# Folding the expert sums of a mixture-of-experts layer: a fold matmul, or transposes and a second add

## The chip, the cores and the metric

The kernel runs on one core of a Trainium2 chip. A core has a matrix engine (TensorE, PE in the profile; its weight loads are the row PEld), a vector engine (VectorE, DVE), an activation engine (ScalarE, ACT), GpSimd (POOL) and a queue engine (SyncE, SP). The metric is the device time of one execution in microseconds.

## The reference

The input is eight images of 16 x 16 tokens with 64 channels, in fp32. A self-attention layer with small projections runs within each image, then a second, unprojected attention on the normalized tokens, and last a mixture of 16 experts, two of which count for each token:

```
logits = einsum('bsd,de->bse', x, gate_w) + gate_b
top_probs, top_idx = top_k(softmax(logits), 2)      # renormalized to a sum of 1
h1 = einsum('bsd,edh->bseh', x, w1)
h2 = einsum('bsd,edh->bseh', x, w2)
hidden = silu(h1) * h2
expert_out = einsum('bseh,eho->bseo', hidden, w3)
y = einsum('bseo,bse->bso', expert_out, dispatch)   # dispatch: zero but for the two chosen experts
out = t + y
```

Here x has 64 channels, a hidden layer has 128, and every expert is computed for every token; the dispatch weight makes the unchosen ones vanish.

## The kernel before

The tokens are cut into four blocks of two images, 512 tokens each. A block goes through the two attentions (the steps of `attend`), then through 16 experts, two of which make a pair. For an expert, TensorE writes `h1` and `h2` (four matmuls of 512 columns: a high and a low part of the weights for each) to one of two pairs of PSUM banks, taken in turn; ScalarE writes the sigmoid product `sil` of `h1`; VectorE multiplies `sil` with `h2` (the function `hidden`, called "product e" below, line 769) and frees the bank with the semaphore `hid_ok`. In `pair_out` TensorE multiplies the two experts of a pair with `w3` into one PSUM bank: the even expert's 64 output channels lie in partitions 0 to 63, the odd expert's in 64 to 127, tokens along the free dimension. `weigh` on VectorE multiplies this with the dispatch weights `dd` (line 803), and GpSimd adds the eight pairs of a block up in `acc` (line 450).

So `acc` holds, for 512 tokens, an even and an odd half that are still to be added, with channels in partitions. The result must have tokens in partitions. `finish` does both: on TensorE four matmuls with `acc` as weights and the constant matrix `fold` (two identities of 64 on top of each other) give four 128 x 64 pieces in `fold_bank`, with `fold_ready` at the end; on VectorE one add of `t2` (the residual) writes `t3`, which is then stored.

The order of the work is written out by hand. `PLAN` is a list of words, and every engine walks over the same list: a word like `index2` is the step `index` of block 2, an `E` is the next expert. `walk` calls `finish(b)` when expert 8 of block b + 1 has been issued, on TensorE and on VectorE alike; pair outputs come four experts after their own experts, and on VectorE some of them one or two experts later still (`HELD`). On VectorE the words after expert 8 of block 1 are the second pair of that group, `finish(0)`, `index2` (four searches for the indices of the top experts, line 724), expert 9, `gap2`, expert 10, `route2` and so on; in block 2 `index3` stands ahead of that place, and in block 3 no such step is left. The last block is folded by a function of its own, `finish_last`.

On VectorE the helper `did` lets an instruction raise the counter `dve_step`, and `after` waits for that count, so that an operation doesn't read what the one ahead of it has not yet written.

The matmuls are recorded at line 830, the helper `mm`; transposes at their own lines (847 for `x`, 938 for `zT`, 965 for `rows`).

```
for dst, c0, ready, freed in ((h1_bank, 0, h1_ready, sil_ok), (h2_bank, H, h2_ready, hid_ok)):
    if nth(b, e) > 2:
        pe.wait_ge(freed, nth(b, e - 2))
```

Of the kernel before, what the change touches and what calls it, by code (L numbers as in the profile page):

```python
# [10 lines left out]
ALU = mybir.AluOpType  # L11
# [3 lines left out]
P = 128  # L15
# [4 lines left out]
def conv_attn_moe_kernel(nc, x, Wf, bf, Wg, bg, Wh, bh, Wo, bo, gamma, gate_w, gate_b, w1, w2, w3, out):  # L20
# [9 lines left out]
    C = x.shape[3]  # L30
# [5 lines left out]
    T = IPB * JT  # L36
# [22 lines left out]
    with ExitStack() as ctx:  # L59
        def sb(name, shape, dt=F32):  # L60
            return ctx.enter_context(nc.sbuf_tensor(name, shape, dt))
# [4 lines left out]
        def sem(name):  # L66
            return ctx.enter_context(nc.semaphore(name))


        ident = sb("ident", [P, P])  # L70
        fold = sb("fold", [P, C])
# [34 lines left out]
        tmp = sb("tmp", [P, BLOCKS, T, C])  # L106
        t2 = sb("t2", [P, BLOCKS, T, C])
# [24 lines left out]
        acc = sb("acc", [P, 2, N])  # L132
        t3 = sb("t3", [P, 2, T, C])
# [3 lines left out]
        h1_bank, h2_bank, o_bank, fold_bank, dT_bank = bank[0:2], [bank[3], bank[2]], bank[4:6], bank[6], bank[7]  # L137
# [75 lines left out]
        t3_ok = sem("t3_ok")  # L213
# [25 lines left out]
        def col(t):  # L239
            return slice(t * P, (t + 1) * P)  # L240
# [7 lines left out]
        def by_tile(ap):  # L248
            return ap.rearrange("p (t n) -> p t n", t=T)
# [30 lines left out]
        def ath(b, p):  # L280

            return b * (PAIRS - 1) + p
# [261 lines left out]
        def _(dve):  # L544
# [19 lines left out]
            for i in range(IPB):  # L564
                r = HALF * i + QUAD
                last = nc.vector.memset(wo_aug[r:r + 1, i, C:C + 1], 1.0)
# [238 lines left out]
            def finish_last():  # L805
                b = BLOCKS - 1
                dve.wait_ge(stored[b % 2], 16 * IPB * (b // 2))
                for i in range(IPB):
                    js = slice(JT * i, JT * i + JT)
                    dve.wait_ge(fold_last_ready, i + 1)  # L810
                    nc.vector.tensor_tensor(t3[:, b % 2, js], by_tile(fold_last_bank[i][:])[:, js, 0:C],
                                            t2[:, b, js], ALU.add).then_inc(t3_last_ok, 1)

            def finish(b):
                if b == BLOCKS - 1:
                    finish_last()
                    return
                dve.wait_ge(fold_ready, b + 1)
                if b >= 2:

                    dve.wait_ge(stored[b % 2], 16 * IPB * (b // 2))
                nc.vector.tensor_tensor(t3[:, b % 2], by_tile(fold_bank[:])[:, :, 0:C],
                                        t2[:, b], ALU.add).then_inc(t3_ok, 1)

            walk(attend, hidden, weigh, finish, apart=1, held=HELD)

        @block.tensor
        def _(pe):
            def mm(out_, lhsT, rhs, start, stop):
                return nc.tensor.matmul(out_, lhsT, rhs, start=start, stop=stop)  # L830
# [188 lines left out]
            def finish_last():  # L1019

                b = BLOCKS - 1
                pe.wait_ge(acc_ok, ath(b, PAIRS - 3))
                pe.wait_ge(sil_ok, nth(b, E - 2))
                for i in range(IPB):
                    for t in range(JT * i, JT * i + JT):
                        mm(fold_last_bank[i][:, t * P:t * P + C], acc[:, b % 2, col(t)], fold[:], t == JT * i, False)
                for i in range(IPB):
                    pe.wait_ge(sum_ok, i + 1)
                    for t in range(JT * i, JT * i + JT):
                        last = mm(fold_last_bank[i][:, t * P:t * P + C], sil[:, 0, col(t)], fold[:],  # L1030
                                  False, t == JT * i + JT - 1)
                    last.then_inc(fold_last_ready, 1)

            def finish(b):

                if b < 2:

                    pe.wait_ge(lg_ok, 3 + b)
                if b >= 1:

                    pe.wait_ge(t3_ok, b)

                if b == BLOCKS - 1:
                    finish_last()
                    return
                pe.wait_ge(acc_ok, ath(b, PAIRS - 1))
                for t in range(T):

                    last = mm(fold_bank[:, t * P:t * P + C], acc[:, b % 2, col(t)], fold[:], t == 0, t == T - 1)
                last.then_inc(fold_ready, 1)  # L1050

            walk(attend, expert, pair_out, finish)


# [24 lines left out]
```

## Time and profile before

| | us |
|---|---|
| median of 3 runs | 157.76 (157.65 to 158.29) |
| the profiled execution, its own time | 158.65 |
| its span, from first to last instruction | 156.8 |
| TensorE busy | 145.1 (93%) |
| VectorE busy | 121.7 (78%) |
| ScalarE busy | 70.9 (45%) |
| GpSimd busy | 57.5 (37%) |

Starts in the rows are microseconds from the start of the span. Matmuls are pipelined and their ends are modelled, so the starts of TensorE's rows tell more than their durations. The duration of a VectorE row also overlaps with the next row; how far apart two operations are is read from start to start. A bracket in a row is the time for which the engine sat idle before it, and what released it.

### The profile page before, as it was taken

What the parts mean: (1) busy time and instruction counts of PE and PEld (TensorE: products, weight loads), DVE (VectorE), ACT (ScalarE), POOL (GpSimd) and SP (SyncE); (2) the same over time, 40 slices, a digit from 0 to 9 for tenths busy, and PEclk for the clock granted to TensorE, in tenths of its full rate; (3) what the DMA queues carried; (4) which work ended last, traced back from release to release, by engine and by line L of the source; (5) the groups of instructions that cost most, each with busy time, mean ns of one, the idle gap of its engine ahead of it and who ended that gap; (6) DMA issues with size and microseconds to landing.
All of it is one profiled execution on the core that took longest, in us unless ns stands there. A gap on an engine that the chain in (4) does not pass through costs nothing.

```text
span 156.8 us, 2428 instructions
## 1 busy us (share of the span) xinstructions
PE 145.1 (93%) x748; PEld 95.3 (61%) x748; DVE 121.7 (78%) x377; ACT 70.9 (45%) x125; POOL 57.5 (37%) x55
## 2 busy tenths in 40 slices
PE   2689877999978999999999999999999999999993
PEld 1357755788856686556547566475484474484453
DVE  6565899397874989999998899786878865855683
ACT  3626866553644836416355245353343452433320
POOL 4000399023530220037467153443343454323540
PEclk9999999999999999999999999999999999999999
DMA  2236670000000004980019910797000008951001
GB/s 69 70 100 197 199 174 6 0 0 0 4 0 0 0 8 116 230 194 3 0 37 242 229 42 8 177 226 166 0 0 4 2 8 213 234 123 36 6 0 33
DMA packets 14354, 12.39 MB, mean 79 GB/s; under 512 B 3844, under 2 KB 10244, under 8 KB 14340
## 3 DMA queue, kind: packets, MB, share of 16 engines
q1 hardware_dynamic: 14036, 12.15, 32.6%
q8 instruction: 6, 0.10, 0.3%
q10 hardware_dynamic: 304, 0.07, 0.2%
q14 instruction: 8, 0.07, 0.1%
HBM read 11.56 MB, written 0.66 MB: 78 GB/s over the span
## 4 chain that ended last, share of the span: by engine, by line
PE 82%; DVE 9%; SPq 2%; ACT 2%; issue 2%; DMA 1%; DVEq 0%
PE bank L830 79%; DVE neg_max L646 3%; SPq L343 1%; DMA bias_row<-in_L_conv_bg_dram 1%; DVE ks L625 1%; SPq L349 1%; PE bank L938 1%; DVE sil L781 1%; DVE zs L704 1%; PE bank L912 1%; DVE v_sb L640 0%; ACT zs L517 0%; DVE xo L803 0%; DVE probs L759 0%; SPq L354 0%
## 5 line engine op out<-in xcount | busy, mean ns | idle before, releaser
L537 ACT ACTIVATE sil<-bank 128x512 f32<-128x512 f32 x63 | 37.6, 598 | 49.4 <-PE bank L830 49.3
L769 DVE TENSOR_TENSOR probs<-sil,bank 128x512 f32<-128x512 f32 x63 | 42.5, 683 | 15.4 <-ACT sil L537 15.1
L450 POOL TENSOR_TENSOR acc<-acc,xo 128x512 f32<-128x512 f32 x26 | 33.7, 1295 | 56.7 <-DVE xo L803 56.5
L830 PE MATMUL bank<-zs,w_hi 128*128 128x512 f32 x128 | 54.0, 422 | 0.0
L830 PE MATMUL bank<-zs,w_lo 128*128 128x512 f32 x128 | 50.5, 394 | 0.0
L830 PEld LDWEIGHTS bank<-zs,w_hi 128*128 128x128 f32 x128 | 24.1, 189 | 17.9 <-issue 10.5
L830 PE MATMUL bank<-probs,w_sb 128*64 128x512 f32 (+1 forms) x132 | 31.1, 592 | 0.0
L830 PEld LDWEIGHTS bank<-zs,w_lo 128*128 128x128 f32 x128 | 24.1, 189 | 3.9
L803 DVE TENSOR_TENSOR xo<-bank,dd 128x512 f32<-128x512 f32 x27 | 18.5, 685 | 0.9 <-PE bank L830 0.8
L830 PEld LDWEIGHTS bank<-probs,w_sb 128*64 128x64 f32 x132 | 8.2, 136 | 15.1 <-issue 12.7
L430 POOL TENSOR_TENSOR w_lo<-dd,w_hi 128x1024 fp32r<-128x1024 f32 x4 | 9.5, 2402 | 15.9 <-ACT w_hi L492 15.9
L830 PEld LDWEIGHTS bank<-ln,probs 128*128 128x128 f32 x64 | 7.4, 192 | 1.6 <-ACT probs L512 1.5
L830 PE MATMUL bank<-ln,probs 128*128 128x65 f32 x64 | 7.7, 276 | 0.8 <-ACT probs L512 0.8
L435 POOL TENSOR_TENSOR rstd<-var_eps,pow_half 128x4 f32<-128x4 f32 x4 | 4.4, 1092 | 10.9 <-DVE var_eps L689 10.9
L443 POOL TENSOR_TENSOR e<-euler,gap 128x4 f32<-128x4 f32 x4 | 4.2, 1060 | 7.1 <-DVE gap L728 6.9
L830 PE MATMUL bank<-xs,small_hl 128*64 128x512 f32 (+1 forms) x16 | 6.6, 504 | 0.0
L847 PE MATMUL bank<-ident,x_sb 128*64 128x128 f32 x16 | 3.6, 381 | 3.2 <-DMA x_sb<-in_x_dram 3.1
L830 PE MATMUL bank<-ones,bias_st 128*64 128x512 f32 (+1 forms) x8 | 4.4, 545 | 2.0 <-DVE bias_st L601 2.0
L466 ACT ACTIVATE xs<-bank 64x512 fp32r<-64x512 f32 x8 | 4.7, 587 | 3.2 <-PE bank L881 2.0
L606 DVE TENSOR_TENSOR xs<-bank,xs 64x512 fp32r<-64x512 f32 x8 | 5.3, 680 | 1.0 <-ACT xs L466 0.9
L512 ACT ACTIVATE probs<-bank,score_bias 128x512 f32<-128x512 f32 x8 | 4.9, 686 | 1.8 <-PE bank L830 1.8
L439 POOL TENSOR_TENSOR rstd<-var_eps,pow_half 128x4 f32<-128x4 f32 x4 | 4.3, 1066 | 3.0 <-DVE var_eps L689 2.9
(116 smaller groups left out, 171.5 us busy)
## 6 DMA issues: line engine op xcount, KB each, us to landing
dd<-dispatch_rows SPq DMA_DIRECT2D x32, 256.0 KB, 5.8
dd<-in_L_ffn_w_dram SPq DMA_DIRECT2D x16, 128.0 KB, 3.0
x_sb<-in_x_dram SPq DMA_DIRECT2D x4, 128.0 KB, 2.3
w_sb<-in_L_ffn_w_dram SPq DMA_DIRECT2D x1, 512.0 KB, 4.1
out_dram<-t SPq DMA_DIRECT2D x7, 64.0 KB, 6.2
dispatch_rows<-dT SPq DMA_DIRECT2D x4, 32.0 KB
out_dram<-t ACTq DMA_DIRECT2D x1, 64.0 KB, 1.6
wo_aug<-in_L_conv_Wo_dram SPq DMA_DIRECT2D x2, 2.0 KB
```

Of the source, the lines that this page charges most:

```text
L430: nc.gpsimd.tensor_tensor(w12_lo[:, es, :], w12[:, es, :], w12_hi[:, es, :].bitcast(F32), ALU.subtract).then_inc(w12_ok, 1)
L435: nc.gpsimd.tensor_tensor(rstd[:, b], var_eps[:, b], pow_half[:], ALU.pow).then_inc(rstd1_ok, 1)
L439: nc.gpsimd.tensor_tensor(rstd[:, b], var_eps[:, b], pow_half[:], ALU.pow).then_inc(rstd2_ok, 1)
L450: nc.gpsimd.tensor_tensor(acc[:, b % 2], acc[:, b % 2], xo[:, p % 2, :], ALU.add).then_inc(acc_ok, 1)
L466: nc.scalar.activation(dst[0:HALF], src[0:HALF], ACT.Copy).then_inc(done, 1)
L512: nc.scalar.activation(probs[:, b, i].rearrange("p m n -> p (m n)"), src[:], ACT.Exp, bias=score_bias[:, 0:1], scale=SCORE_SCALE).then_inc ...
L537: nc.scalar.activation(sil[:, e % 2, :], h1_bank[e % 2][:], ACT.Silu).then_inc(sil_ok, 1)
L606: return nc.vector.tensor_tensor(dst, src[0:HALF], upper[0:HALF].bitcast(F32), ALU.subtract)
L646: nc.vector.tensor_reduce(neg_max[:, b, JT * i:JT * i + JT], src[:].rearrange("p (j n) -> p j n", j=JT), AX_X, ALU.max, negate=True).then_ ...
L769: nc.vector.tensor_tensor(hid[:, e % HIDS, :], sil[:, e % 2, :], h2_bank[e % 2][:], ALU.mult).then_inc(hid_ok, 1)
L803: nc.vector.tensor_tensor(dst, o_bank[p % 2][:], dd[:, b % 2, p, :], ALU.mult).then_inc(xo_ok, 1)
L830: return nc.tensor.matmul(out_, lhsT, rhs, start=start, stop=stop)
```

## The change

For blocks 0 to 2 the four fold matmuls become four transposes of `acc`, 128 x 128 each, against the identity `ident`. After a transpose, partition is token, and of its 128 columns the first 64 are the even experts' sum and the last 64 the odd experts'. `fold_bank` is thus filled over all its 512 columns instead of half of them. VectorE now adds the even half to `t2` into `tmp`, waits for that, and adds the odd half to `tmp` into `t3`. Block 3 keeps the fold matmuls in `finish_last`.

```diff
@@ finish(b) on VectorE @@
                 if b >= 2:
                     dve.wait_ge(stored[b % 2], 16 * IPB * (b // 2))
-                nc.vector.tensor_tensor(t3[:, b % 2], by_tile(fold_bank[:])[:, :, 0:C],
-                                        t2[:, b], ALU.add).then_inc(t3_ok, 1)
+                did(nc.vector.tensor_tensor(tmp[:, b], by_tile(fold_bank[:])[:, :, 0:C], t2[:, b], ALU.add), b, "even")
+                after(b, "even")
+                nc.vector.tensor_tensor(t3[:, b % 2], by_tile(fold_bank[:])[:, :, C:2 * C], tmp[:, b],
+                                        ALU.add).then_inc(t3_ok, 1)
@@ finish(b) on TensorE @@
                 pe.wait_ge(acc_ok, ath(b, PAIRS - 1))
                 for t in range(T):
-
-                    last = mm(fold_bank[:, t * P:t * P + C], acc[:, b % 2, col(t)], fold[:], t == 0, t == T - 1)
+                    last = nc.tensor.transpose(fold_bank[:, col(t)], acc[:, b % 2, col(t)], ident[:])
                 last.then_inc(fold_ready, 1)
```

## Rows read from the trace of the kernel before

**Rows 1.** The page: busy time by engine; the chain that ended last

```profile
PE 145.1 (93%) x748; PEld 95.3 (61%) x748; DVE 121.7 (78%) x377; ACT 70.9 (45%) x125; POOL 57.5 (37%) x55
...
PE 82%; DVE 9%; SPq 2%; ACT 2%; issue 2%; DMA 1%; DVEq 0%
```

**Rows 2.** Groups by line and form: count, busy us, mean ns, idle before

```profile
L830 PE MATMUL bank<-fold,acc 128*128 128x64 f32 x32 | 4.1, 270 | 0.0
...
L938 PE MATMUL bank<-ident,ln 128*128 128x128 f32 x8 | 1.5, 272 | 0.0
...
L822 DVE TENSOR_TENSOR t<-bank,t 128x256 f32<-128x256 f32 x3 | 1.2, 416 | 0.0
```

**Rows 3.** Timeline of TensorE, three stretches (start us, duration us)

```profile
13.57 0.60 PE L847 MATMUL bank<-ident,x_sb 128*64 128x128 f32 x4
13.93 0.48 PE L830 MATMUL bank<-ones,bias_st 128*64 128x512 f32 x1
...
59.35 0.38 PE L938 MATMUL bank<-ident,ln 128*128 128x128 f32 x2
59.48 0.48 PE L830 MATMUL bank<-zs,w_hi 128*128 128x512 f32 x1
...
89.28 1.00 PE L830 MATMUL bank<-fold,acc 128*128 128x64 f32 x8
90.08 0.47 PE L830 MATMUL bank<-zs,w_hi 128*128 128x512 f32 x1
```

**Rows 4.** Timeline of VectorE around the add of block 0

```profile
90.24 0.68 DVE L803 TENSOR_TENSOR xo<-bank,dd 128x512 f32<-128x512 f32 x1
90.84 0.42 DVE L822 TENSOR_TENSOR t<-bank,t 128x256 f32<-128x256 f32 x1
91.17 0.08 DVE L724 MATCH_VALUE_LOAD top_i<-top_v,lg 128x8 f32 x1
...
91.68 0.17 DVE L724 FIND_INDEX8 top_i<-top_v,lg 128x8 uint32<-128x16 f32 x1
91.76 0.67 DVE L769 TENSOR_TENSOR probs<-sil,bank 128x512 f32<-128x512 f32 x1
```

**Rows 5.** Timeline of VectorE in the attention: pairs of dependent operations

```profile
31.64 0.42 DVE L658 TENSOR_TENSOR tmp<-bank,rden 128x256 f32<-128x256 f32 x1
32.10 0.42 DVE L662 TENSOR_TENSOR t<-tmp,x_sb 128x256 f32<-128x256 f32 x1
...
56.58 0.42 DVE L693 TENSOR_TENSOR tmp<-t,mv 128x256 f32<-128x256 f32 x1
57.11 0.43 DVE L699 TENSOR_TENSOR ln<-tmp,rstd 128x256 f32<-128x256 f32 x1
```

**Rows 6.** Timeline of TensorE at expert 11 of block 1

```profile
92.26 0.40 PE L830 MATMUL bank<-zs,w_lo 128*128 128x512 f32 x1
92.48 0.19 PEld L830 LDWEIGHTS bank<-zs,w_hi 128*128 128x128 f32 x1 [0.27 <-DVE probs L769]
92.49 0.49 PE L830 MATMUL bank<-zs,w_hi 128*128 128x512 f32 x1
92.82 0.40 PE L830 MATMUL bank<-zs,w_lo 128*128 128x512 f32 x1
```

**Rows 7.** Timeline after the fold of block 1: add, product 9, expert 11

```profile
115.78 0.42 DVE L822 TENSOR_TENSOR t<-bank,t 128x256 f32<-128x256 f32 x1
116.39 0.69 DVE L769 TENSOR_TENSOR probs<-sil,bank 128x512 f32<-128x512 f32 x1 [0.20 <-ACT sil L537]
...
117.65 0.40 PE L830 MATMUL bank<-zs,w_lo 128*128 128x512 f32 x1
```

**Rows 8.** Timeline after the fold of block 2: add, product 9, expert 11

```profile
140.09 0.41 DVE L822 TENSOR_TENSOR t<-bank,t 128x256 f32<-128x256 f32 x1
140.70 0.69 DVE L769 TENSOR_TENSOR probs<-sil,bank 128x512 f32<-128x512 f32 x1 [0.20 <-ACT sil L537]
...
141.96 0.40 PE L830 MATMUL bank<-zs,w_lo 128*128 128x512 f32 x1
```

## The prediction, made before the changed kernel had run

> **What bounds the kernel now.** I read the page first. TensorE is busy 93% of the span and carries 82% of the chain that ended last, VectorE 78% and 9% [rows 1]. So a saving on TensorE looks like a gain and an added VectorE operation looks covered. The change does both, so the shares can't decide it, and I went to the three places where it acts.
>
> The groups by line and form give the pieces. The fold matmul has 32 records: four blocks of eight, so each of the four matmuls of a block appears twice. The transposes of `zT` have 8 records for four blocks of two, so a transpose appears once. The add of `finish` on VectorE takes 416 ns, three times [rows 2].
>
> The timelines around each fold then show the order. TensorE runs the fold of block 0 between the experts 8 and 9 of block 1, then experts 9, 10 and 11. VectorE runs, in its own order: product 8 (`hidden`), a weighing (`weigh`), the add of `finish`, then product 9. Two experts share the h2 banks in turn, so TensorE's h2 matmuls of expert 11 wait for `hid_ok` of expert 9, the sign that product 9 has read its bank. That wait is where the two engines meet after every fold, and the whole prediction rests on it.
>
> **The change on TensorE.** Removed per block: four fold matmuls, eight records. From their first start to the start of the next expert matmul is 90.08 - 89.28 = 0.80 us. Added: four transposes against `ident`. The transposes of `x` in block 3 stand just like this among other matmuls: four of them, 13.93 - 13.57 = 0.36 us to the next start. Two transposes of `ln`, whose weights are 128x128 like those of `acc`, take 59.48 - 59.35 = 0.13 us, so the step from one transpose to the next is (0.36 - 0.13) / 2 = 0.115, as it is from one fold record to the next, 0.80 / 7 = 0.114 [rows 3]. Half the records cost half. TensorE saves 0.80 - 0.36 = 0.44 us a block, 1.32 us in three. The bounds of the saving are 0 (four transposes as long as eight records) and 0.80; the result below hardly depends on it.
>
> **The change on VectorE.** Removed: one add of 0.416 us. Added: two of the same shape, 128x256 fp32, one operand in PSUM, and a wait of the second for the first. The first add has the place of the old one. An instruction that doesn't depend on the add starts 91.17 - 90.84 = 0.33 us after it [rows 4], and this remains the price behind the second add. New is the distance d from the first add to the second. No fold of before shows it, so I bound it. Below, it is 0.33, as if there were no dependence. Above, it is 57.11 - 56.58 = 0.53, where the dependent operation has two waits in front of it. Between them stands the nearest pair: a 128x256 multiply out of PSUM into `tmp`, followed at once by an add that waits for it alone, through the same `did` and `after`: 32.10 - 31.64 = 0.46 [rows 5]. I take d = 0.46.
>
> [...]
>
> **Fold 0.** VectorE doesn't idle from 90.24 to the end of product 9: weighing, add at 90.84, the four index searches from 91.17, product 9 at 91.76 [rows 4]. TensorE's weight load for h2 of expert 11 waits for product 9: 0.27 us of idle that ends with it at 92.48; its matmuls start at 92.49 and 92.82, so 1.06 us after the product's start at 91.76 [rows 6]. TensorE's own pace would have put the second only about 0.1 us earlier (the spacing is 0.33 here, 0.23 in 92.49 - 92.26). So VectorE already sets the time here, with no spare. With the change the first add starts at the same 90.84: what stands ahead of it is untouched and the fold is ready earlier still. Everything queued behind the new wait moves by d: the index searches, product 9 to 92.22, the gap and route of block 2, on which GpSimd and the transpose of `rows` wait. TensorE reaches expert 9 0.44 us earlier and gives it all back in a longer wait at expert 11; the second h2 matmul starts at 92.22 + 1.06 = 93.28 instead of 92.82. **Fold 0: +0.46 us.** From there TensorE, the row transpose and the loads behind it go on later by the same amount. I find nothing that waits for a time of its own, so nothing gives it back.
>
> **Folds 1 and 2.** No index search stands between the add and product 9 here, and VectorE waits 0.20 us for the sigmoid product of ScalarE before product 9. Fold 1: add at 115.78, product 9 at 116.39, second h2 matmul of expert 11 at 117.65 [rows 7]. With TensorE 0.44 earlier, that input is there 0.44 earlier, at about 115.95, but VectorE is free only at 115.78 + 0.46 + 0.33 = 116.57. So product 9 starts at 116.57, and the second h2 matmul not before 116.57 + 1.06 = 117.63. **Fold 1: 117.63 - 117.65 = -0.02 us.** The saving of 0.44 is lost in a new wait of the same place. Fold 2 is the same picture: 140.09 + 0.79 + 1.06 = 141.94 against 141.96 [rows 8]: **-0.02 us.** In both, even a transpose that saved nothing would change this by only some hundredths, as the wait ends at the same time and only the prefetch of the weights is lost.
>
> What else moves: the adds' results are stored later by what they are later, long before anything needs the buffer; block 3's own fold is not changed; no DMA is added or removed.
>
> **The sum.** d + (d - 0.48) + (d - 0.48) = 3d - 0.96, with d = 0.46: +0.42 us. The profiled execution took 158.65 us (span 156.8): it would take 159.07 (span 157.2). Its time lies 0.89 over the median of the runs, 157.76, so I add the difference to the median: **158.18 us**, +0.27%. Half a per cent, 0.79 us, is about what a measurement of this kernel can tell from no change. With the bounds of d the sum is +0.03 (0.33) to +0.63 (0.53), so 157.8 to 158.4; with a scatter of the median of some 0.3 us, the likeliest case's own range is 157.6 to 158.6.
>
> **Rivals.**
> - *TensorE keeps all it saves* (faster). For it: 82% of the chain, and VectorE's average of 78%. Then 3 x 0.44 = 1.32 less, 156.44 us. Against it: the wait for product 9 is in the trace already at fold 0, and at the others VectorE's spare is 0.20 us, where d asks for 0.46. Chance 0.10. A half of it, folds 1 and 2 keeping 0.44 and fold 0 losing 0.46, gives -0.42, 157.34; for this, product 9 would have to come 0.42 earlier than the adds allow. Chance 0.07.
> - *The second add starts as soon as an independent one* (no change). d = 0.33, so 3 x 0.33 - 0.96 = +0.03, 157.79 us. For it: the smallest spacing of rows 4. Against it: rows 5. [...] Chance 0.12.
> - *The wait on the first add is dearer than any pair shown* (slower). Its place is the same h2 wait of expert 11, three times. From d = (0.79 + 0.96) / 3 = 0.58 it costs over half a per cent; at 0.53 it costs 0.63. A d of 0.65 would give +0.99, 158.75. For it: with two waits in front the distance is 0.53 already, and the first add carries waits on semaphores too. Against it: the second add has one wait. Chance 0.15.
>
> The forecast has the remaining 0.56. The forecast, the no-change rival and the half of the first lie within 0.5% (0.75, less 0.02 for scatter, 0.01 to each side). The range goes from 157.1, under the half case, to 158.9, over the slower rival's example; the full gain and the far end of the slow rival are left out. Chances: faster 0.11, same 0.73, slower 0.16.
>
> **What would show it.** Each step has its place in the profile after: four transposes per fold, 0.36 us to the next expert matmul where 0.80 was; two adds 0.46 apart, the next instruction 0.33 later; the weight load of h2 of expert 11 idle for VectorE's product at all three folds, about 1.2 (0.27 + 0.46 + 0.44), 0.6 and 0.6 us; the row transpose of block 2 0.46 later against the start of fold 0. The prediction is wrong if the h2 loads of expert 11 don't wait on VectorE after folds 1 and 2 (then faster), if the adds are 0.6 us or more apart (slower), or if the time lost at fold 0 is regained ahead of fold 1.

## The result, and the profile after

The changed kernel took 159.27 us (median of 4, 158.69 to 159.45), the kernel before beside it 157.85 (4 executions, 157.65 to 158.29, among them the three that the prediction started from). The ratio is 1.008, with a 95% interval of 1.0045 to 1.0114: slower, by 1.4 us at the medians, and outside the forecast range of 157.1 to 158.9. The profiled execution took 159.16 us with a span of 157.4, against 158.65 and 156.8 of the kernel before: in this pair the difference is 0.5 us. Why 1.4 and 0.5 stand side by side is the main question of what follows.

The page of the changed kernel, busy time by engine and the chain that ended last, against [rows 1]:

```profile
PE 144.6 (92%) x736; PEld 93.9 (60%) x736; DVE 122.4 (78%) x380; ACT 71.0 (45%) x125; POOL 57.5 (37%) x55
...
PE 78%; DVE 11%; ACT 3%; issue 3%; SPq 2%; DMA 1%; DVEq 0%
```

TensorE has 12 records fewer, VectorE three more, and VectorE and ScalarE have grown on the chain at TensorE's cost.

The timeline of the changed kernel around fold 0 (TensorE's line 1050 is the transposes, VectorE's 822 and 824 the two adds), against [rows 3, 4, 6]:

```profile
89.36 0.60 PE L1050 MATMUL bank<-ident,acc 128*128 128x128 f32 x4
89.71 0.48 PE L832 MATMUL bank<-zs,w_hi 128*128 128x512 f32 x1
90.92 0.41 DVE L822 TENSOR_TENSOR tmp<-bank,t 128x256 f32<-128x256 f32 x1
91.37 0.42 DVE L824 TENSOR_TENSOR t<-bank,tmp 128x256 f32<-128x256 f32 x1
91.71 0.08 DVE L724 MATCH_VALUE_LOAD top_i<-top_v,lg 128x8 f32 x1
...
92.30 0.67 DVE L769 TENSOR_TENSOR probs<-sil,bank 128x512 f32<-128x512 f32 x1
...
93.02 0.19 PEld L832 LDWEIGHTS bank<-zs,w_hi 128*128 128x128 f32 x1 [1.18 <-DVE probs L769]
93.02 0.50 PE L832 MATMUL bank<-zs,w_hi 128*128 128x512 f32 x1 [0.74 <-DVE probs L769]
...
93.36 0.40 PE L832 MATMUL bank<-zs,w_lo 128*128 128x512 f32 x1
```

The transposes take 0.35 us to the next expert matmul. The adds are 0.45 apart, and the index search follows 0.34 later. The weight load for h2 of expert 11 now waits 1.18 us for product 9, and TensorE itself stands still for 0.74. From the start of the fold to the second h2 matmul it is 93.36 - 89.36 = 4.00 us, against 92.82 - 89.28 = 3.54 in [rows 3, 6]: 0.46 more.

The same after the folds of blocks 1 and 2 in the changed kernel, against [rows 7, 8]:

```profile
116.31 0.42 DVE L822 TENSOR_TENSOR tmp<-bank,t 128x256 f32<-128x256 f32 x1
...
116.76 0.42 DVE L824 TENSOR_TENSOR t<-bank,tmp 128x256 f32<-128x256 f32 x1
...
117.10 0.68 DVE L769 TENSOR_TENSOR probs<-sil,bank 128x512 f32<-128x512 f32 x1
...
117.83 0.19 PEld L832 LDWEIGHTS bank<-zs,w_hi 128*128 128x128 f32 x1 [0.60 <-DVE probs L769]
...
118.17 0.40 PE L832 MATMUL bank<-zs,w_lo 128*128 128x512 f32 x1
...
140.61 0.42 DVE L822 TENSOR_TENSOR tmp<-bank,t 128x256 f32<-128x256 f32 x1
...
142.13 0.19 PEld L832 LDWEIGHTS bank<-zs,w_hi 128*128 128x128 f32 x1 [0.60 <-DVE probs L769]
...
142.47 0.40 PE L832 MATMUL bank<-zs,w_lo 128*128 128x512 f32 x1
```

The wait of 0.20 us for ScalarE ahead of product 9 is gone, and TensorE waits instead, 0.60 us at the weight load. From the first add to the second h2 matmul it is 1.86 us after both folds, against 117.65 - 115.78 = 1.87 in [rows 7] and 141.96 - 140.09 = 1.87 in [rows 8]: what the transposes saved is gone. The time lost at fold 0 stays lost: from the start of fold 0 to that of fold 1 it is 24.93 us before and 25.38 after, from fold 1 to fold 2 24.30 in both.

Two rows of VectorE span the whole expert stage: the first product of an expert and the last add of the kernel (line 811). In the kernel before:

```profile
53.42 1.28 DVE L769 TENSOR_TENSOR probs<-sil,bank 128x512 f32<-128x512 f32 x2
...
154.50 0.29 DVE L811 TENSOR_TENSOR t<-bank,t 128x128 f32<-128x128 f32 x1 [0.35 <-PE bank L830]
```

and in the changed kernel:

```profile
53.49 1.28 DVE L769 TENSOR_TENSOR probs<-sil,bank 128x512 f32<-128x512 f32 x2
...
155.01 0.29 DVE L811 TENSOR_TENSOR t<-bank,t 128x128 f32<-128x128 f32 x1 [0.35 <-PE bank L832]
```

154.50 - 53.42 = 101.08 us before, 155.01 - 53.49 = 101.52 after: +0.44. This distance, called the expert stage below, turned out to be the best ruler of this study.

### The profile page after: what moved, and what is told of

It reads as the page before. It is cut to its first block, busy times and chain, and to the rows that moved or that the text cites. A ratio compares the mean times of both kernels' runs of the same rounds, so it can differ in the third digit from the quotient of the medians.

```text
span 157.4 us, 2407 instructions
## 1 busy us (share of the span) xinstructions
PE 144.6 (92%) x736; PEld 93.9 (60%) x736; DVE 122.4 (78%) x380; ACT 71.0 (45%) x125; POOL 57.5 (37%) x55
## 4 chain that ended last, share of the span: by engine, by line
PE 78%; DVE 11%; ACT 3%; issue 3%; SPq 2%; DMA 1%; DVEq 0%
PE bank L832 76%; DVE neg_max L646 3%; SPq L343 1%; DVE probs L769 1%; DMA bias_row<-in_L_conv_bg_dram 1%; DVE xo L803 1%; DVE ks L625 1%; ACT sil L537 1%; SPq L349 1%; PE bank L940 1%; PE bank L1050 1%; DVE sil L781 1%; DVE zs L704 1%; PE bank L914 1%; ACT zs L517 0%
```

## The experiments

Theory A: the steps of the forecast hold (the wait of expert 11 for product 9, three times, +0.42 us), and the rest of the measured 1.4 us is scatter between executions. Theory B: the change has a further cost of some 0.9 us that the one profiled pair doesn't show.

**The two kernels again.** No edit; the kernel before, and the changed kernel.

> The kernel before, unchanged, timed against itself. Theory A (the forecast was right in its steps, and the measured ratio of 1.008 is mostly the scatter between executions): ratio 1.000, with single times over a range of half a per cent or more, as 157.65 to 158.65 so far. Theory B (the change costs a further 0.9 us that the one profiled pair doesn't show): ratio 1.000, and a narrow scatter, well under 0.5 us.

> The changed kernel, unchanged, timed again. Theory A: about +0.42 us, ratio 1.0027, under the lower end of the first interval (1.0045). Theory B: about +1.3 us, ratio 1.008 again.

The kernel before against itself gave 1.0005 (0.9977 to 1.0034), with single times from 157.70 to 159.23. The changed kernel gave 1.0049 (1.0025 to 1.0073): this interval holds A's 1.0027 and no longer 1.008, though its middle lies between the two theories. The scatter of 1.5 us speaks for A. In the profiles the expert stage took 101.07 us (53.62 to 154.69) and 101.48 (54.16 to 155.64). The changed kernel's whole span was 158.0 this time, 0.6 longer than in its first profile, and all of that came ahead of the first product.

**One part alone.** The adds alone: in the kernel before, VectorE's add becomes two.

```diff
-                nc.vector.tensor_tensor(t3[:, b % 2], by_tile(fold_bank[:])[:, :, 0:C],
-                                        t2[:, b], ALU.add).then_inc(t3_ok, 1)
+                did(nc.vector.tensor_tensor(tmp[:, b], by_tile(fold_bank[:])[:, :, 0:C], t2[:, b], ALU.add), b, "even")
+                after(b, "even")
+                nc.vector.tensor_tensor(t3[:, b % 2], by_tile(fold_bank[:])[:, :, 0:C], tmp[:, b],
+                                        ALU.add).then_inc(t3_ok, 1)
```

> The fold matmuls stay, VectorE adds in two operations (the second adds the folded sum once more, so the sum of the experts is counted twice in blocks 0 to 2). Theory A (the h2 wait of expert 11): +0.46 at fold 0 and between 0 and 0.1 at folds 1 and 2, in all +0.46 to +0.66 us, ratio 1.003 to 1.004. Theory B with its cost on VectorE: +1.3 us or more, ratio 1.008 or more.

The transposes alone: the kernel before with TensorE's edit only.

```diff
-                    last = mm(fold_bank[:, t * P:t * P + C], acc[:, b % 2, col(t)], fold[:], t == 0, t == T - 1)
+                    last = nc.tensor.transpose(fold_bank[:, col(t)], acc[:, b % 2, col(t)], ident[:])
```

> Four transposes, but VectorE adds once (the odd experts are left out of the result in blocks 0 to 2). Theory A: nothing at fold 0, where VectorE sets the time; at folds 1 and 2 TensorE keeps its 0.44 us each: -0.88 us, ratio 0.9944. Theory B with its cost on TensorE: +0.0 us or more, ratio 1.000 or above.

The adds alone gave 1.0028 (1.0002 to 1.0054), and an expert stage of 101.56 us (51.85 to 153.41): +0.48. The transposes alone gave 0.9948 (0.9923 to 0.9972), and 100.18 us (53.73 to 153.91): -0.90. Both are A's sizes; what B asked for, 1.3 us or more from the adds or no gain from the transposes, appears in neither. The timeline of the kernel with the transposes alone after fold 1 shows where the gain is kept:

```profile
116.08 0.42 DVE L822 TENSOR_TENSOR t<-bank,t 128x256 f32<-128x256 f32 x1
...
116.41 0.68 DVE L769 TENSOR_TENSOR probs<-sil,bank 128x512 f32<-128x512 f32 x1
...
117.52 0.39 PE L830 MATMUL bank<-zs,w_lo 128*128 128x512 f32 x1
```

With one add product 9 follows after 0.33 us, and from the add to the second h2 matmul it is 1.44 us instead of 1.87. The parts don't add up to the whole: -0.90 and +0.48 make -0.42, but both together cost +0.44. Either edit has its effect at the same wait, where only the later of two things counts.

**The same work at another place.** In the changed kernel VectorE's walk calls `finish` later; TensorE's order stays. The diff is an excerpt: where `at` is given, the old call of `finish` is left out, and only VectorE's walk gets it.

```diff
+        FINISH_AT = {E + 14: 0, 3 * E: 1, 3 * E + 12: 2}
...
@@ walk @@
+                if at is not None and n in at:
+                    finish(at[n])
                 expert(n // E, n % E)
```

> The changed kernel, but VectorE runs finish(0) to finish(2) later: just ahead of product 14 of block 1, product 0 of block 3 and product 12 of block 3, where the trace of before shows it waiting 0.53, 1.48 and 1.44 us for ScalarE. TensorE's order is untouched. Theory A (the adds cost only where product 9 stands behind them): fold 0 -0.33 (product 9 starts 0.33 earlier than before, then VectorE sets the time), folds 1 and 2 -0.44 each, in all -1.21 us, ratio 0.9924. Theory B (a further cost that comes with the two adds themselves, wherever they stand): not faster than -0.4 us, ratio above 0.9975.

> The kernel before with its fold matmuls and its one add, the add moved to the same later places. Theory A: fold 0 gives -0.10 (TensorE's own pace takes over), folds 1 and 2 nothing: ratio 0.9994. If the place alone were what pays, it would be near e5, 0.992.

The changed kernel with its adds later gave 0.9901 (0.9872 to 0.993), 156.99 us, and an expert stage of 99.85 us (52.70 to 152.55): -1.23, where -1.21 was worked out. The kernel before with its one add later gave 0.9992 (0.9967 to 1.0017) and 100.98 us (53.75 to 154.73): -0.10, as worked out. So neither the place nor the transposes alone bring this. The timeline of the changed kernel with the adds later, at fold 0 (its lines stand three further down):

```profile
88.56 0.60 PE L1053 MATMUL bank<-ident,acc 128*128 128x128 f32 x4
...
90.71 0.67 DVE L772 TENSOR_TENSOR probs<-sil,bank 128x512 f32<-128x512 f32 x1
...
91.43 0.19 PEld L835 LDWEIGHTS bank<-zs,w_hi 128*128 128x128 f32 x1 [0.39 <-DVE probs L772]
...
91.77 0.40 PE L835 MATMUL bank<-zs,w_lo 128*128 128x512 f32 x1
...
97.20 0.42 DVE L825 TENSOR_TENSOR tmp<-bank,t 128x256 f32<-128x256 f32 x1
97.65 0.43 DVE L827 TENSOR_TENSOR t<-bank,tmp 128x256 f32<-128x256 f32 x1
97.99 1.28 DVE L772 TENSOR_TENSOR probs<-sil,bank 128x512 f32<-128x512 f32 x2
```

From the fold to the second h2 matmul it is now 91.77 - 88.56 = 3.21 us, 0.33 less than before. The adds stand in front of a product whose result TensorE doesn't yet need.

**Where the scatter is.** The spans of the profiles so far differ ahead of the first product. TensorE's timeline of the second profile of the changed kernel at the start:

```profile
8.70 0.66 PE L832 MATMUL bank<-ones,bias_st 128*64 128x512 f32 x1 [2.20 <-DVE bias_st L601]
9.16 1.06 PE L832 MATMUL bank<-xs,small_hl 128*64 128x512 f32 x2
10.01 0.63 PE L832 MATMUL bank<-ones,bias_st 128*64 128x512 f32 x1
...
16.57 0.39 PE L832 MATMUL bank<-ones,bias_st 128*64 128x512 f32 x1
16.80 0.63 PE L832 MATMUL bank<-xs,small_hl 128*64 128x512 f32 x2
17.27 0.51 PE L832 MATMUL bank<-small_hl,xs 128*128 128x32 f32 x4
```

and of the kernel with the adds alone:

```profile
8.52 0.42 PE L832 MATMUL bank<-ones,bias_st 128*64 128x512 f32 x1 [2.02 <-DVE bias_st L601]
8.78 0.63 PE L832 MATMUL bank<-xs,small_hl 128*64 128x512 f32 x2
9.24 0.39 PE L832 MATMUL bank<-ones,bias_st 128*64 128x512 f32 x1
```

Three 512-column matmuls take 10.01 - 8.70 = 1.31 us in the first and 9.24 - 8.52 = 0.72 in the second, with the same instructions. The granted clock, the share of TensorE's full speed that the chip gave in a stretch, reads 1.00 from 8 to 12 us in both. In the first they reach the later spacing (0.70 for three, 16.57 to 17.27) only after 14 us. I gave TensorE something to do while it waits ahead of the first of these:

```diff
+                if (step, b) == ("f", 0):
+                    for _ in range(4):
+                        mm(bank[5][:, 0:P], ident[:], ident[:], True, True)
                 if step in ("f", "g"):
```

> The kernel before with four unused 128x128 matmuls of the identity by itself, into a bank that is free then, in TensorE's wait of 2 us ahead of its first projection. The profiles so far differ from one another only up to about 15 us, where TensorE's 512-column matmuls go from 0.43 us apart to 0.23, at another time in each execution (before 8.5 us in one, after 14 us in another); from the first product of an expert on, all agree to 0.05 us. If this is the whole scatter, the matmuls here make the rise come earlier: ratio 0.990 to 0.996 and single times within 0.8 us. If the scatter has another source, ratio 1.000 to 1.003 and the same scatter as before.

> The changed kernel with the same four matmuls. Theory A: over the kernel before with them by 0.42 us (0.0027 of the ratio). Theory B: over it by 0.9 us or more (0.0055).

The kernel before with this: 157.74 us, ratio 0.9938 (0.9911 to 0.9966), single times at 156.99 to 157.10 (four) and 157.74 to 157.99 (five). The changed kernel: 158.02, ratio 0.9968 (0.994 to 0.9996), from 157.49 to 159.13. The lowest times are 0.50 apart, the medians 0.28, the ratios 0.0030. The start is a source of the scatter, but the scatter did not vanish as expected. Three such matmuls more, ahead of the first transposes (`fill(n)` issues n of them; the four of above are now `fill(4)`):

```diff
+            pe.wait_ge(ident_ok, 1)
+            fill(3)
             pe.wait_ge(ident_ok, 3)
```

> The kernel before with seven unused matmuls of the identity by itself: three ahead of the first transposes, four ahead of the first projection. With four alone, single times began at 156.99 and lay at two levels, 157.0 and 157.9. Theory A (the scatter is the moment at which TensorE's matmuls get closer together): nearly all times at the lower level, 157.0 to 157.2, ratio 0.991 to 0.993. If the scatter has another source, two levels again.

> The changed kernel with the same seven matmuls. Theory A: 0.42 us over the kernel before with them, 157.4 to 157.6, with a narrow scatter. Theory B (a further cost that the profiled pair doesn't show): 0.8 us over it or more.

> The changed kernel with VectorE's adds at the later places and with the seven matmuls. Theory A: the two gains add up: 1.21 us under the kernel before with the seven matmuls, 155.8 to 156.0, ratio 0.984.

> The changed kernel a third time, unchanged. Theory A: +0.42 us, ratio 1.0027, within the scatter of the start; theory B: 1.005 to 1.008 once more.

The kernel before: 157.06 us, all six times between 157.00 and 157.15; ratio 0.9904 (0.9873 to 0.9935). The changed kernel: 157.65, ratio 0.9985 (0.995 to 1.002), six of twelve times between 157.42 and 157.55 and the others up to 159.65. With the adds later: 155.79 us, 0.9837 (0.9802 to 0.9873). The expert stage of the three was 101.09, 101.52 and 99.83 us. The changed kernel without filling, a third time: 1.0012 (0.9987 to 1.0037), 158.66 us, an interval that lies wholly under the first one.

One question was left: a theory C, in which the change makes the higher times more frequent. Both kernels with seven matmuls ran twice more on one chip.

> The kernel before with seven filling matmuls, again. Theory A (the higher times come from the start alone, which the change doesn't touch): lowest level 157.0 to 157.15 and some times above it, in a share like that of the changed kernel. Theory C (the change itself makes them more frequent): none or nearly none above it.

> The changed kernel with them, again. Theory A: lowest level 157.4 to 157.55, 0.42 over the kernel before, and a share above it like that of the kernel before. Theory C: about half of the times above it, where the kernel before has none.

> The kernel before with seven filling matmuls once more, for the share of times above the lowest level: theory A, like that of the changed kernel; theory C, none or nearly none.

> The changed kernel with seven filling matmuls once more, for the share of times above the lowest level: theory A, like that of the kernel before; theory C, about half.

The medians were 157.76, 158.29, 157.40 and 157.55 (ratios 0.9968, 0.9962, 0.9949, 0.9943). With the runs above, 13 of 30 times of the kernel before lie at its lowest level (under 157.2, median 157.07) and 16 of 36 of the changed kernel at its own (under 157.6, median 157.45): 43% and 44%. The levels are 0.38 apart, the means of all (157.68 and 158.06) as well. The two limits were set after the times were seen, but the mean granted clock on record for each execution sorts them without any limit on the time: with 0.995 or more there are 17 of 30 times of the kernel before (157.00 to 157.60) and 21 of 36 of the changed kernel (157.27 to 157.75), 57% and 58%; with 0.989 or less the times run from 157.57 to 159.40 and from 158.28 to 159.94. C falls. That six of six stood at the lowest level the first time may be chance or that chip; the two later runs were on another one. The seven matmuls don't settle the scatter alone. The stretches of the kernel before with seven matmuls show the rest. In its first profile (length; busy us and count of PE, PEld, DVE, ACT, POOL; then the granted clock, DMA share, GB/s):

```profile
22.00:24.00 2.00, 1.08 (x8) 0.85 (x9) 1.49 (x3) 1.70 (x4) 2.00 (x2) 1.00 0.31 71
24.00:26.00 2.00, 1.77 (x14) 1.33 (x13) 1.97 (x4) 1.53 (x3) 1.50 (x1) 1.00 0.02 4
26.00:28.00 2.00, 2.00 (x19) 1.57 (x19) 1.06 (x3) 1.40 (x4) 0.00 (x0) 1.00 0.00 0
```

and in its second:

```profile
20.00:22.00 2.00, 1.14 (x8) 0.63 (x8) 2.00 (x4) 0.26 (x1) 2.00 (x2) 1.00 1.02 237
22.00:24.00 2.00, 0.60 (x4) 0.35 (x4) 0.87 (x2) 2.00 (x4) 2.00 (x2) 0.99 0.31 71
24.00:26.00 2.00, 1.95 (x9) 1.93 (x10) 1.95 (x4) 0.83 (x2) 1.53 (x1) 0.50 0.02 4
26.00:28.00 2.00, 2.00 (x13) 1.83 (x11) 1.28 (x4) 1.47 (x3) 0.00 (x0) 0.66 0.00 0
```

The granted clock is at 0.50, the level of 1.2 GHz, from about 24 to 27 us. The same is seen in the changed kernel (0.52 and 0.63 in these two stretches of its second profile with seven matmuls). Ahead of it, TensorE waits for VectorE's maxima and is busy for 1.14 and then 0.60 of 2 us. That alone doesn't decide: in the first profile it is busy for 1.08 of 2 us in that stretch, and the clock stays at 1.00. The last pair takes this up, with two matmuls behind the transposes of the maxima of blocks 0 to 2:

```diff
                     last.then_inc(rows_ready, 1)
+                    if b < BLOCKS - 1:
+                        for _ in range(2):
+                            mm(b0[HALF:P, 0:P], ident[:, 0:HALF], ident[:], True, True)
```

> The changed kernel with the adds at the later places, the seven filling matmuls, and two more behind the transposes of the maxima of blocks 0 to 2 each, into the unread half of the bank, where TensorE waits 0.6 us for VectorE. If the fall of the granted clock behind this stretch is the rest of the scatter: nearly all times at the lowest level, 155.7 to 155.9, ratio 0.983. If it has another source: a third or more of the times above it, as in the run beside.

> The same kernel with the seven matmuls alone, again: lowest level 155.7 to 155.8, and a third to a half of the times above it, up to 2 us. Ratio 0.983 to 0.987.

With the stretch filled: 155.98 us, ratio 0.9852 (0.9828 to 0.9876), all six times within 155.66 to 156.08. Without: 156.38, 0.9884 (0.9852 to 0.9917), 155.98 to 157.16. In the profile of the filled one TensorE is busy for 1.98 and 1.78 of 2 us there, and the clock stays up:

```profile
20.00:22.00 2.00, 1.98 (x15) 1.37 (x16) 2.00 (x4) 0.54 (x1) 2.00 (x2) 1.00 1.14 268
22.00:24.00 2.00, 1.78 (x14) 1.13 (x13) 1.18 (x3) 1.96 (x4) 2.00 (x2) 1.00 0.21 46
24.00:26.00 2.00, 1.77 (x13) 1.32 (x13) 1.97 (x4) 1.27 (x3) 1.58 (x1) 1.00 0.01 4
```

The scatter shrank from 1.2 to 0.4 us as expected, though six executions of each are few, the two ratios' intervals overlap, the median was a little above the 155.7 to 155.9 expected, and without the filling even the lowest time (155.98) was above its level of 155.7 to 155.8. The recorded clocks speak more plainly: all six executions of the filled one have 0.995 or more, five of the six without have 0.989 or less. The changed kernel with its adds later and the filled start is the shortest of the study, 1.2% to 1.6% under the kernel before (0.9837, 0.9852 and 0.9884 in its three runs, the second with the stretch filled too).

## Why the prediction was wrong

By its steps:

- *TensorE's saving*, 0.44 us a fold: 0.36 was forecast for four transposes, 0.35 was measured. Right.
- *The distance between the adds*, d = 0.46: 0.45, with 0.34 behind. The rival with d = 0.33 falls. The Trainium skill ("VectorE: DVE Perf Modes", "The DRAIN you can't avoid") tells of a measured chain of eight copies in which a semaphore after each cost nothing extra. The trace of these two adds doesn't agree, and decides here: the add that waits came 0.45 us after the first, an operation that doesn't depend on the second add 0.34 after it.
- *Fold 0*, +0.46: 4.00 against 3.54 us, +0.46, and the row transpose of block 2 came 6.19 us after the fold's start against 5.74. Waits of 1.2, 0.6 and 0.6 us at the weight load were forecast, 1.18, 0.60 and 0.60 measured.
- *Folds 1 and 2*, -0.02 each: -0.01 each (1.86 against 1.87).
- *The sum*, +0.42: the expert stage is 0.44 longer in the first pair of profiles, and over the whole study it took 101.06 to 101.12 us in six profiles of the kernel before and 101.48 to 101.55 in seven of the changed kernel, with and without filling; 0.38 lies between the lowest levels with a filled start. The rival in which TensorE keeps all it saves falls with the wait of 0.60 us; the dearer wait of the slower rival, d over 0.58, falls with d = 0.45.
- *From the sum to the time*: "Its time lies 0.89 over the median of the runs, 157.76, so I add the difference to the median: 158.18 us", with "a scatter of the median of some 0.3 us". **This step failed**, by the start and by the scatter. The 157.76 is the median of three executions, and lower than most: in the later comparisons of this study the kernel before ran 142 times, from 157.62 to 159.50, with a median of 158.34. The start was 0.58 too low. The changed kernel ran 24 times after its first four, with a median of 158.91; the first four, at 159.27, lay 0.36 above that, so the median of four missed by more than the 0.3 allowed. That the profiled execution, at 158.65, stood over all three others was in sight, and the forecast took it for an offset where it was the scatter.

From 158.18 to 159.27 it is 1.09 us: the 0.58 of the start, the 0.36 of the draw, and 0.15 by which the two later medians lie further apart (0.57) than the forecast 0.42. So the first ratio, 1.008, is mostly a matter of which executions were drawn: repeats gave 1.0049 and 1.0012, both with intervals that hold the traces' 0.44 us, which is 1.0028. That the four and four executions of the first comparison differed by their start is an inference: of them only two profiles were seen. With the third set of the changed kernel (158.66) the same forecast would have stood within its range, so the size of the miss is in part luck. What the 0.15 is stays open. It doesn't lie in the expert stage, and where the start was at its best the rest was equal too: with seven matmuls the first product began at 51.76 us in the first profiles of both kernels.

## What to carry to other kernels

Where two engines meet at one wait, only the later one counts: what TensorE saved three times was lost there, since VectorE's added operation stood in front of the very product that TensorE needed next. The same two edits gave 1.2 us as soon as the adds stood ahead of a product with spare time. And before a change of half a per cent is forecast or measured, look at how far single executions lie apart and where in the span; a distance between two rows of the trace that leaves the scattering stretch out told 0.4 us from nothing in every profile of the two kernels, where medians of four executions missed it by 1 us.

## What the runs showed of the hardware that was not expected

The same instructions at the start took 1.31 us for three matmuls in one execution and 0.72 in another, with a granted clock of 1.00 in the rows of both. The change from one spacing to the other came at a time of its own in each traced execution without filling, between under 8.5 and over 14 us, and moved most of the rest of the span: the first product came at 51.85 and 54.16 us, 2.3 apart, of which 0.18 lay ahead of the first of these matmuls. The recorded mean clock doesn't mark this: among the 142 executions of the kernel before, 0.996 goes with 157.62 to 158.22 us (17 of them) and 1.000 with 158.68 to 159.50 (43), the longer times.

With the filling matmuls the closer spacing was there from the first projection on in every profile. A second thing then stood out: the granted clock fell to 0.50 somewhere between 22 and 28 us in five of the ten profiles with a filled start but without the matmuls behind the maxima, and in the one with them it stayed at 1.00. It isn't a thing of the filling alone, as a mean clock of 0.989 is on record for 18 of the 142 executions too, though none of them was traced. Matmuls whose results nobody reads took 0.6 to 1.2 us off the median of the kernel before by this alone (157.74, 157.06, 157.76 and 157.40 against 158.37, 158.21, 158.48 and 158.48 beside them).
